# A rewritten selective scan, a re-ordered latent projection, VectorE sums of half results and more filler products in a twelve-layer kernel

## The edit

- Scan: B and C are spread by four products of 512 columns from a masked copy of `dbc` (VectorE makes it). VectorE makes all four inputs, reading B from PSUM; the sums over states go to 8 accumulated identity products of 128 columns per chunk on TensorE, and VectorE adds their two halves. No piece reductions stand between the chunks.
- Latent pieces: 512 columns in one product (6 products a piece), a listed order in which values stand beside the scan, 22 instead of 30 pieces done at the scan's end, 44 instead of 43 after the experts.
- Half results: the three copies and `fold` products go; VectorE adds both halves to x. Three last products (L1_xattn, the ternary MLP, the gated attention) are laid on two column tiles, and their halves added so too.
- More clock products: two shapes after the last products of L1_xattn for one, one in the gated attention, and three for two ahead of two layers.

```diff
...
+def paired_products(nc, out, pairs, tokens, weights):
+    for k in range(pairs):
+        for c in range(2):
+            last = nc.tensor.matmul(out[c * S:(c + 1) * S], tokens(k, c), weights(k, c), start=(k == 0), stop=(k == pairs - 1))
+    return last
...
+def add_halves(nc, env, dve, step, out, done, count):
+    dve.wait_ge(done, count)
+    for c in range(2):
+        step(nc.vector.tensor_tensor(env.x[:], env.x[:], out[c * S:(c + 1) * S], ALU.add))
...
-    BESIDE = (7, 8, 9, 10, 12, 17, 22, 27, 30)
+    DIRECT = 4
+    BESIDE = (7, 8, 9, 11, 15, 17, 19, 20, 22)
...
-        for part in range(2):
-            for o in range(IC):
-                last = project(nc, ps[:, 1 + part, o * S:(o + 1) * S],
-                               lambda k: w_in[:, k, (IC * part + o) * P:(IC * part + o + 1) * P], KD,
-                               lambda k: env.hT[:, k, :])
-            last.then_inc(self.up_done, 1)
+        def up(part, o):
+            return project(nc, ps[:, 1 - part, o * S:(o + 1) * S],
+                           lambda k: w_in[:, k, (IC * part + o) * P:(IC * part + o + 1) * P], KD, lambda k: env.hT[:, k, :])
+        for o in range(IC):
+            last = up(0, o)
+        last.then_inc(self.up_done, 1)
...
+        pe.wait_ge(self.apart_ready, 1)
+        for m in range(2):
+            if m == 1:
+                env.latent_keys.tensor_pieces(pe, self.BESIDE[3])
                 pe.wait_ge(self.mag_ready, 1)
-            for n in range(8):
-                row = self.RANK + 8 * m + n
-                last = nc.tensor.matmul(ps[:, (4, 5, 2, 3)[m], n * S:(n + 1) * S],
-                                        env.ident[0:self.R, row:row + 1].broadcast_to([self.R, P]), self.dbc[:],
+            for half in range(2):
+                last = nc.tensor.matmul(ps[:, 4 - 2 * m + half, :], self.side[:, m:m + 1].broadcast_to([self.R, P]),
+                                        self.apart[:, 8 * half:8 * half + 8, :].rearrange("r n t -> r (n t)"),
                                         start=True, stop=True)
-            if m % 2 == 1:
-                last.then_inc(self.spread_done, 1)
+            last.then_inc(self.spread_done, 1)
+        def sums(c, first, last):
+            for pair in range(first, last):
+                done = nc.tensor.matmul(ps[:, 1 if c < IC - 1 else 4, c * P:(c + 1) * P], env.ident[:],
+                                        self.prod[:, 2 * pair:2 * pair + 2, :].rearrange("p n t -> p (n t)"),
+                                        start=(pair == 0), stop=(pair == self.STATES // 2 - 1))
+            return done
+        half = self.STATES // 4
+        for c in range(IC - 1):
+            env.latent_keys.tensor_pieces(pe, self.BESIDE[4 + c])
+            pe.wait_ge(self.prod_ready, c + 1)
+            sums(c, 0, 2 * half).then_inc(self.summed, 1)
         env.latent_keys.tensor_pieces(pe, self.BESIDE[7])
+        pe.wait_ge(self.prod_ready, IC)
+        sums(IC - 1, 0, half)
+        pe.wait_ge(self.prod_ready, IC + 1)
+        sums(IC - 1, half, 2 * half).then_inc(self.summed, 1)
+        out = lambda c: nc.tensor.matmul(ps[0:S, 0, 0:D], self.y[:, c, :], w_out[:, c, :], start=(c == 0), stop=(c == IC - 1))
         pe.wait_ge(self.y_ready, 1)
-        project(nc, ps[0:S, 1, 0:D], lambda c: self.y[:, c, :], IC, lambda c: w_out[:, c, :]).then_inc(env.norm.out_done, 1)
+        for c in range(IC - 1):
+            out(c)
+        pe.wait_ge(self.y_ready, 2)
+        out(IC - 1).then_inc(env.norm.out_done, 1)
...
+        def inputs(c):
+            wide = [P, self.STATES, S]
+            wait(dve, self.scanned, c)
+            nc.vector.tensor_tensor(self.u[:], self.dtx[:, c, :].unsqueeze(1).broadcast_to(wide),
+                                    ps[:, 4:6, :].rearrange("p b n -> p (b n)").rearrange("p (n t) -> p n t", t=S),
+                                    ALU.mult).then_inc(self.u_ready, 1)
+        def products(c, first, last):
+            half = S * self.STATES // 2
+            nc.vector.tensor_tensor(flat(self.prod[:])[:, first * half:last * half],
+                                    flat(self.state[:])[:, first * half:last * half],
+                                    ps[:, 2 + first:2 + last, :].rearrange("p b n -> p (b n)"), ALU.mult)\
+                .then_inc(self.prod_ready, 1)
+        inputs(0)
         for c in range(IC):
             dve.wait_ge(self.dA_ready, c + 1)
             dve.wait_ge(self.u_ready, c + 1)
-            nc.vector.tensor_tensor_scan(flat(self.state[:]), flat(self.dA[:, c % 2]), flat(self.u[:, c % 2]), 0.0,
+            nc.vector.tensor_tensor_scan(flat(self.state[:]), flat(self.dA[:, c % 2]), flat(self.u[:]), 0.0,
                                          ALU.mult, ALU.add).then_inc(self.scanned, 1)
+            if c + 1 < min(IC, self.DIRECT):
+                wait(dve, self.scanned, c)
+                self.logs(c + 1).then_inc(self.logs_ready, 1)
+            if c + 1 < IC:
+                inputs(c + 1)
             dve.wait_ge(self.scanned, c + 1)
-            if c + 2 < IC:
-                self.logs(c + 2).then_inc(self.logs_ready, 1)
+            wait(dve, self.summed, c)
             dve.wait_ge(self.spread_done, 2)
-            nc.vector.tensor_tensor(flat(self.state[:]), flat(self.state[:]), ps[:, 2:4, :].rearrange("p b n -> p (b n)"),
-                                    ALU.mult).then_inc(self.prod_ready, 1)
-            dve.wait_ge(self.prod_ready, c + 1)
-            step(nc.vector.tensor_reduce(self.raw[:, c, :], self.state[:].rearrange("p n t -> p t n"), AX.X, ALU.add))
             if c + 1 < IC:
-                env.latent_keys.vector_pieces(dve, self.BESIDE[4 + c])
-        step(nc.vector.tensor_tensor(self.y[:], self.y[:], self.raw[:], ALU.add))
-        dve.wait_ge(self.z_ready, 1)
-        nc.vector.tensor_tensor(self.y[:], self.y[:], self.zb[:], ALU.mult).then_inc(self.y_ready, 1)
-        env.latent_keys.vector_pieces(dve, self.BESIDE[7])
-        add_out(nc, env, dve, step, ps[0:S, 1, 0:D], env.norm.out_done, self.n + 1)
+                products(c, 0, 2)
+            else:
+                products(c, 0, 1)
+                products(c, 1, 2)
+            if c + 1 < IC:
+                dve.wait_ge(self.prod_ready, c + 1)
+        def outputs(first, last):
+            dve.wait_ge(self.summed, last)
+            sums = ps[:, 1 if last < IC else 4, :].rearrange("p (c h t) -> p c h t", c=IC, h=2)
+            rows = slice(first, last)
+            step(nc.vector.tensor_tensor(self.raw[:, rows], self.y[:, rows], sums[:, rows, 0, :], ALU.add))
+            step(nc.vector.tensor_tensor(self.raw[:, rows], self.raw[:, rows], sums[:, rows, 1, :], ALU.add))
+            dve.wait_ge(self.z_ready, 1)
+            nc.vector.tensor_tensor(self.y[:, rows], self.raw[:, rows], self.zb[:, rows], ALU.mult).then_inc(self.y_ready, 1)
+        outputs(0, IC - 1)
+        outputs(IC - 1, IC)
...
-    BESIDE = (33, 37, 43)
+    BESIDE = (22, 39, 44)
+    LOOPS = (22, 25, 27, 29, 31, 33, 37, 39)
...
-        pe.wait_ge(self.sums_ready, 1)
-        nc.tensor.matmul(ps[0:S, 0, 0:D], env.fold[:], self.sums[:], start=True, stop=True).then_inc(env.norm.out_done, 1)
...
-        act.wait_ge(self.down_done, E)
-        nc.scalar.copy(self.sums[:], ps[:, 2, 0:D]).then_inc(self.sums_ready, 1)
...
+    HALVES = 2
+    STEPS = HALVES * CC
+    RING = 4
+    COLS = INNER // HALVES
     BH = COLS // LD
+    ORDER = ("k0 k1 k2 k3 v0 v1 v2 t0 v3 t1 v4 v5 t2 v6 t3 v7 k4 k5 k6 t4 k7 t5 k8 t6 k9 t7 k10 t8 k11 t9 k12 t10 k13 t11 "
+             "v8 v9 v10 t12 v11 v12 k14 v13 k15 t13 v14 v15 t14 t15")
+    LAST = {2: ("values", CC - 1), 3: ("keys", CC - 1)}
+    FETCH, CAST, SPLIT = {("keys", 8): 3}, {("keys", 5): 2, ("keys", 10): 3}, {("keys", 6): 2, ("keys", 11): 3}
...
-                for s in range(2):
-                    c = 2 * (n % self.STEPS) + s
-                    rows = slice(c * P, (c + 1) * P)
-                    last = split_products(nc, bank[:, s * self.COLS:(s + 1) * self.COLS], KD,
-                                          lambda k: (self.xnT[:, k, rows], self.rest_low[:, k, rows]),
-                                          lambda k: (high[:, k, :], low[:, k, :]))
+                rows = slice(c * P, (c + 1) * P)
+                last = split_products(nc, bank, KD, lambda k: (self.xnT[:, k, rows], self.rest_low[:, k, rows]),
+                                      lambda k: (high[:, k, :], low[:, k, :]))
...
-        project(nc, ps[0:S, 0, 0:D], lambda m: self.outT[:, m // 2, (m % 2) * S:(m % 2 + 1) * S], PAIRS,
-                lambda m: wout[:, m, :]).then_inc(env.norm.out_done, 1)
-        keep_clock(nc, env, 2, 1, BANK // 2)
+        paired_products(nc, ps[:, 0, 0:D], PAIRS // 2, lambda k, c: self.outT[:, k, c * S:(c + 1) * S],
+                        lambda k, c: wout[:, 2 * k + c, :]).then_inc(env.norm.out_done, 1)
+        keep_clock(nc, env, 2, 1)
+        keep_clock(nc, env, 2, 1, BANK // 4)
...
```

(127 more changed lines are left out.)

159 lines of the change are left out of this document (78 added, 81 removed).

## The program it belongs to

```python
x = x + L0_xattn(layernorm(x), ctx)              # sigmoid cross attention
# selective scan, 512 channels, 16 states, 64 steps
x_, z = split(u @ W_in.T + b_in)
dbc = x_ @ W_x.T + b_x                           # 16 delta columns, 16 of B, 16 of C
delta = softplus(dbc[:, :16] @ W_dt.T + b_dt)
h_t = h * exp(delta_t * A) + x_t * delta_t * B_t ;  y_t = sum over states (h_t * C_t)
x = x + ((y + x_ * D) * silu(z)) @ W_out.T + b_out
x = x + L0_ffn(layernorm(x))                     # 8 experts, top 2, computed densely
x = x + L1_xattn(ctx, layernorm(x))              # keys and values = layernorm(ctx) @ Wkv (256 x 2048), keys normalised by head
...                                              # eight more layers: attention and feed-forward kinds
```

## Baseline

| | |
|---|---|
| median of 3 runs | 437.68 us (434.6 to 440.86) |
| the profiled execution | 435.59 us; span 433.8 us on the slowest core, 426.6 to 433.8 us over the eight |
| granted TensorE clock, mean | 0.969 on the slowest core, 0.969 to 0.976 over the eight |
| busy: TensorE / its weight loads | 390.9 us (90%) / 248.8 us (57%) |
| busy: VectorE / ScalarE / GpSimd | 208.6 (48%) / 161.2 (37%) / 80.9 us (19%) |
| DMA | 74.51 MB, mean 172 GB/s |
| VectorE add of a result to x (L437) | x8, mean 412 ns |
| split products of the latent pieces (L140 to L142) | 384 instructions of 256 columns, 116.3 us busy |

### One profiled run, no edit

The page is one execution under the profiler, slowest core; times in us unless marked ns, Lnnn a source line. Parts: engine busy times, 40 slices in busy tenths (PEclk is TensorE's granted clock), DMA queues, the critical chain, the costliest instruction groups (busy, mean ns, idle before and its releaser), DMA issues. The chain is left out here.

```text
span 433.8 us, 7050 instructions; the slowest of 8 cores (426.6 to 433.8 us)
## 1 busy us (share of the span) xinstructions
PE 390.9 (90%) x2903; PEld 248.8 (57%) x2903; DVE 208.6 (48%) x431; ACT 161.2 (37%) x275; POOL 80.9 (19%) x68
## 2 busy tenths in 40 slices
PE   7989899978999888999988889799888999997995
PEld 6466699977645466647843532346634674544353
DVE  0275648998532326437516675152324655463610
ACT  0238625555721124567413621131232640513311
POOL 0010054897540206510000100000000002200000
PEclk9899995869999999999999999999899999999999
DMA  7999230102999998700009999997200005761810
GB/s 112 357 329 302 87 113 1 48 2 53 206 327 337 344 338 300 273 18 2 3 12 287 331 302 334 287 351 261 97 0 0 3 2 196 224 261 61 259 45 6
DMA packets 12336, 74.51 MB, mean 172 GB/s; under 512 B 1424, under 2 KB 1808, under 8 KB 4752
## 3 DMA queue, kind: packets, MB, share of 16 engines
q1 hardware_dynamic: 12160, 73.93, 53.1%
q10 hardware_dynamic: 144, 0.13, 0.1%
HBM read 73.99 MB, written 0.07 MB: 171 GB/s over the span
## 5 line engine op out<-in xcount | busy, mean ns | idle before, releaser
L194 POOL TENSOR_TENSOR ln_rstd<-ln_mv,half_less 64x1 f32<-64x1 f32 x15 | 8.2, 544 | 245.5 <-DVE ln_mv L187 245.5
L140 PE MATMUL psum<-lk_weights_high,lk_xnT_part 128*128 128x256 f32 x128 | 40.1, 313 | 2.0 <-ACT lat_v L1032 1.5
L141 PE MATMUL psum<-lk_weights_part,lk_xnT_part 128*128 128x256 f32 x128 | 38.1, 298 | 0.0
L142 PE MATMUL psum<-lk_weights_high,ctxT_part 128*128 128x256 f32 x128 | 38.1, 298 | 0.0
L1047 POOL TENSOR_TENSOR lk_roots<-lk_sizes,half_less 128x8 f32<-128x8 f32 x16 | 30.5, 1909 | 35.3 <-DVE lk_sizes L1070 35.1
L151 PE MATMUL psum<-weight_ring,hT 128*64 128x512 f32 (+1 forms) x148 | 33.6, 579 | 1.3 <-DMA weight_ring<-in_stream 1.0
L159 PE MATMUL psum<-consts 128*128 128x512 f32 (+1 forms) x70 | 32.4, 578 | 1.6 <-PEq L2811 1.6
L140 PEld LDWEIGHTS psum<-lk_weights_high,lk_xnT_part 128*128 128x128 f32 x128 | 26.2, 205 | 5.3 <-ACT lat_v L1032 2.6
L142 PEld LDWEIGHTS psum<-lk_weights_high,ctxT_part 128*128 128x128 f32 x128 | 26.7, 208 | 0.0
L141 PEld LDWEIGHTS psum<-lk_weights_part,lk_xnT_part 128*128 128x128 f32 x128 | 26.4, 206 | 0.0
L1019 ACT COPY lk_xn<-psum 128x512 f32<-128x512 f32 x16 | 9.4, 586 | 31.9 <-PE psum L142 31.9
(11 more groups left out here) (462 smaller groups left out, 798.0 us busy)
## 6 DMA issues: line engine op xcount, KB each, us to landing
weight_ring<-in_stream SPq DMA_DIRECT2D x41, 1024.0 KB, 13.7
more_weights<-in_stream SPq DMA_DIRECT2D x11, 1024.0 KB, 16.2
params<-in_params SPq DMA_DIRECT2D x2, 1075.0 KB, 17.9
lk_weights<-in_latent_weights SPq DMA_DIRECT2D x4, 512.0 KB, 11.8
weight_ring<-in_stream SPq DMA_DIRECT2D x3, 512.0 KB, 18.0
moe_b<-in_b SPq DMA_DIRECT2D x2, 768.0 KB, 11.8
more_weights<-in_stream SPq DMA_DIRECT2D x2, 768.0 KB, 12.0
ctxT<-in_ctxT SPq DMA_DIRECT2D x2, 512.0 KB, 9.9
```

Of the source, the lines that this page charges most:

```text
L140: nc.tensor.matmul(out, sh, mh, start=(k == 0), stop=False)
L141: nc.tensor.matmul(out, sh, ml, start=False, stop=False)
L142: last = nc.tensor.matmul(out, sl, mh, start=False, stop=(k == chunks - 1))
```

## Expected

It took VectorE (34.1 of 41 us busy, clock 0.75) to bound the scan and DMA (1.00), with TensorE 43.4 of 46 us busy, the experts. 437.7 less 9 (scan and experts) less 4.7 (tails) gave 424 us, range 416 to 433.

## Measured

The kernel now needs 1.7% more time.

| | before | changed |
|---|---|---|
| median | 439.27 us (434.6 to 446.64) | 448.58 us (443.47 to 470.68) |
| ratio of the compared runs | | 1.0172, 95% interval 1.0118 to 1.0225 |
| profiled execution / span | 435.59 / 433.8 us | 443.64 / 441.8 us |
| TensorE / its loads / VectorE / ScalarE / GpSimd busy | 390.9 / 248.8 / 208.6 / 161.2 / 80.9 us | 405.2 / 239.2 / 208.8 / 159.4 / 62.5 us |

A forecast was written before the change was run, and what follows sets the result against it.

The forecast's parts named there:

- a less disturbed clock: Scan and experts: counted with the 512-column products towards 9 us net, with no size of its own.
- 9 us net: Scan and experts together: the net saving counted for this whole stretch, 9 us.
- The strongest case for the other side: Experts become TensorE-bound, low-clock sums delay chunks: 433 us (within 2%, 0.22); a late weight batch: about 447 (slower, 0.04).
- 10 won: From first scan to end: VectorE loses reductions and scan contention, takes on three inputs; 10 us less.
- 7 given back: Experts: key or value pieces moved there from the scan overfill TensorE's 3 us to spare; about 7 us come back.
- The last steps of the layers: Tails on the path: fold tails three times 0.6 us, latent 1.4, ternary 1.0, gated attention 0.5; together 4.7 us.
- GpSimd's input beside a scan: Scan: of four scans taking 11.3 us, the one beside a GpSimd input must be well over the rest.

The follow-up runs named there:

- Fillers: The kernel before with 18 products of 512 columns that nothing reads added in its scan, about 15 us of TensorE work: 456.82 us.

## Looking back

### Why the prediction was wrong

The main cause of the measured outcome is a clock, not work. In the profiled run of the first comparison four of the eight cores of the changed kernel were granted 0.8125 of TensorE's clock for 160 us, from 65 to 225 us, and ended at 437 to 442 us; the other four did the same work at a mean clock of 0.99 to 1.00 and ended at 417 to 423 us. The other three runs had such cores too, on one to three of their four pairs. The metric is the slowest core, so some 20 us of clock covered about 9 us of saved work. Cores free of that clock took 420.3 us in the median over all comparisons, those of the kernel before 429.7 us.

**The step that failed** is the clock in the sum. The words "With 512-column products and a less disturbed clock I count 9 us net" took it that a clock without falls to 0.5 is a clock of 1.00. That held on half the cores of the profiled run: they went from 0.97 to 0.99 and over. The other half came to 0.92 to 0.93. The profile of the kernel before had no third level in it, and no term of the sum was for one. The strongest case for the other side was looked for in the order of work, at 433 or 447 us, and not in the clock.

**The work came out close as a whole, less well in its parts.** The changed kernel took 424.87 us in its one run with all cores free, and 424 was the forecast; that near a hit is part luck. Seven runs of the kernel before, free on all cores and on the same chip, took 434.85 us in the median, so the change was worth 10.0 us there and not the 13.7 of the forecast, which started from 437.7.

The 9 us net for scan and experts are not what the stated terms add up to: 10 won and 7 given back leave 3, and what fills up to 9 was put down to the 512-column products and the clock, without a price. A free core of each kernel measured 2.6. From the first scan to the end of the layer about 10 us were to be won and 11.2 were (36.8 to 25.6 us); ahead of the first scan, where the small spreads stood, came 4.5 more (20.8 to 16.3). With the small spreads put back free cores took 426.0 us and not 420.3, so that part is worth some 6. The 512-column products are worth 0.6 (420.9 us with 256 columns). The experts were to give back about 7 us and gave 13 (51.2 to 64.2): five matrix pieces and four turns moved into a stretch whose TensorE was already busy 48.9 of 51 us, which made 9.9 us more of TensorE's work and 3.1 us more of waits. The pieces load ScalarE too, and TensorE's waits for it there rose from 1.7 to 4.8 us; that the pieces are what holds ScalarE up was not tested alone.

The last steps of the layers (adding half results, last products on two column tiles) were put at 4.7 us; behind the experts the free cores differ by 6.2 us (9.5 in all, less 2.6 and the 0.7 before the scan), which holds other things too. GpSimd's input beside a scan was rightly seen as a cost: without it every scan took 2.29 us, where one had taken 4.4.

**What did not make the difference.** With the split products two of 256 columns again, free cores took 420.9 us against 420.3, and the long stretch of low clock (150 us or more) was there about as often, on 16 of 32 core pairs against 18. With B and C spread by small products again, the clock fell to 0.5 for 10 to 14 us in the scan of the traced runs, and the long stretch still came (13 of 32 in that setting, 3 of 24 in another where the unaltered changed kernel had none). Fillers that kept the kernel before at full clock through its scan did not bring the 0.8125 there (none of 20 pairs), but on that chip the changed kernel had no long stretch either (none of 24), so this speaks neither for the load of the scan as a cause nor clearly against it.

**What is shown and what stays open.** Shown: the 0.8125 clock comes on pairs of cores and moves the verdict, and the changed kernel is not alone in having it. The kernel before with fillers has it in its trace; unaltered, it has pairs with the same drop of the mean clock and the same cost in time. With one chip the changed kernel was faster (433.29 against 445.32 us, ratio 0.9764); on another its median was 444.85 against 437.78 us, and later on that same chip 451.34 against 458.4. So the chip and the moment decide much: the unaltered kernel before went from 437.78 to 458.4 us on one chip.

Open: whether the change makes it more frequent. In one setting the changed kernel had the long stretch on 12 of 28 pairs against 5 of 48, in another on 18 of 32 against 21 of 44, in a third on none of 24 against 2 of 28. In the first comparison it had it on 8 of 16, and the kernel before in all likelihood on none: its four runs took 434.6 to 446.64 us, and in the other settings each of its runs with a long stretch took 450.07 us or more. That is two settings of four with the changed kernel well ahead, but the pairs of one run are not independent. Where the stretch was traced from 15 to 17 us on, it began ahead of the scan, so the scan's full rate did not draw that one. Two parts of the change were undone, and neither takes the stretch away; the sums on TensorE, the new order of the pieces and the added clock products were not tried alone.

### What to carry to other kernels

On all eight cores look at each core's span and clock before anything else, and compare cores in the same clock: 420.3 against 429.7 us was the change, and 448.58 against 439.27 us was the change with the low clock on some of its cores. A saving of 2% is less than one such stretch costs a core (10 us for the short, 25 for the long in the median, some 19 where that was the early one alone), so a verdict wants several chips and moments, with the old kernel beside the new. And side work moved into a stretch whose TensorE is 96% busy comes back in full, whatever the DMA share there says: here 13 us, of which 9.9 were TensorE's own and the rest waits, mostly for ScalarE, which the same work had loaded.

### What the runs showed of the hardware

- The traces show a third granted level of TensorE, 0.8125. It came to cores in pairs (0/1, 2/3, 4/5, 6/7), within 0.3 us on both. Its onsets in the traces lie at 15 to 17 us, at 65 us and at 354 to 378 us, the last 6 to 11 us into the gated latent attention, for the changed kernel, its variants and the kernel before with fillers alike; the early ones ended at 176 to 178 us in one setting and at 225 us in another, the late ones only with the kernel. A fall to 0.5 for 3.4 us in between did not end it.
- It is dear where TensorE is full and cheap elsewhere: the experts, with TensorE 92% busy at full clock, took 74.4 to 75.8 us for 64.2 (a factor of 1.16 to 1.18 with one or two falls to 0.5 in it; the clock alone would be 1.23). The scan, where VectorE works chunk after chunk without a gap, took 43.2 for 41.9 with the low clock over its last 27 us, and 44.6 with the low clock over all of it.
- A scan of 128x1024 on VectorE took 2.29 us alone and 4.41 us beside GpSimd's product of the same size, which itself took 3.16 us; it ended 2.15 us after that product, nearly its own length.
- Busy time is not length: 384 split products of 256 columns are 110.6 us busy, 192 of 512 columns 77.8 us, and free cores of the two kernels differ by 0.6 us.
